# A deformable-convolution kernel whose engines follow tables of half steps, with a ring of four PSUM banks and the second pair's first convolution in the head

**Profiler page.** One profiled execution on the slowest core, in us unless ns is written; L12 is line 12 of the kernel. 1 busy time (PEld: TensorE's weight loads), 2 busy tenths in 40 slices (PEclk: granted clock), 3 DMA queues, 4 the chain that ended last, 5 costly groups with the idle time before them and its releaser, 6 DMA issues.

```text
span 197.2 us, 4601 instructions
## 1 busy us (share of the span) xinstructions
PE 161.3 (82%) x1614; PEld 116.5 (59%) x1614; DVE 105.4 (53%) x244; ACT 110.6 (56%) x246; POOL 63.5 (32%) x128
## 2 busy tenths in 40 slices
PE   7898589698999986975898995984999777999830
PEld 2363237477677764853575872663567574899620
DVE  0405487439665753496565763369365656853022
ACT  3106585537777655494668564368576747673301
POOL 8300363324344432223244441213334434442010
PEclk9999996999999999997999998899699999999995
DMA  6990250000005100000015000000005200100001
GB/s 201 263 207 0 53 147 2 2 5 0 3 19 145 40 7 3 0 0 3 0 49 134 20 7 3 0 0 0 3 2 134 70 3 3 61 2 3 3 0 60
DMA packets 11987, 8.19 MB, mean 42 GB/s; under 512 B 3116, under 2 KB 10796, under 8 KB 11960
## 3 DMA queue, kind: packets, MB, share of 16 engines
q1 hardware_dynamic: 11672, 7.57, 14.9%
q10 hardware_dynamic: 288, 0.27, 0.4%
HBM read 3.31 MB, written 0.59 MB: 20 GB/s over the span
## 4 chain that ended last, share of the span: by engine, by line
PE 60%; issue 16%; DVE 14%; ACT 7%; POOL 2%; DVEq 1%; POOLq 0%; ACTq 0%
PE vb L893 12%; PE ob L910 11%; PE ob L820 10%; PE ib L870 8%; PE xb L861 8%; PE vb L982 5%; DVE s L683 3%; DVE pos L631 3%; ACT ya L486 2%; ACT xa L505 2%; PE ob L807 2%; DVE xn L620 1%; ACT val L520 1%; PE ob L849 1%; DVE off_c L628 1%
## 5 line engine op out<-in xcount | busy, mean ns | idle before, releaser
L406 POOL TENSOR_SCALAR xa<-xa 120x384 f32<-120x384 f32 x108 | 54.8, 511 | 110.1 <-ACT xa L505 109.8
L683 DVE SCALAR_TENSOR_TENSOR s<-xa,ib 120x384 f32<-120x384 f32 x108 | 58.7, 550 | 37.4 <-PE ib L870 27.9
L505 ACT ACTIVATE xa<-xb 120x384 f32<-120x384 f32 x108 | 51.4, 485 | 32.0 <-PE xb L861 31.3
L910 PE MATMUL ob<-val,w_d 128*64 128x192 f32 x432 | 43.2, 326 | 0.7 <-issue 0.7
L861 PE MATMUL xb<-pos,soon 68*64 68x384 f16 x216 | 38.6, 343 | 3.8 <-ACT xa L505 3.3
L870 PE MATMUL ib<-ytent,soon 128*64 128x384 f16 x216 | 38.5, 340 | 1.8 <-DVE s L683 1.3
L893 PE MATMUL vb<-s,shifted 120*64 120x216 f32 (+2 forms) x352 | 36.0, 327 | 0.1
L910 PEld LDWEIGHTS ob<-val,w_d 128*64 128x64 f32 x432 | 33.7, 136 | 3.6 <-issue 1.8
L893 PEld LDWEIGHTS vb<-s,shifted 120*64 120x64 f32 x352 | 24.8, 143 | 5.7 <-ACT val L523 0.5
L820 PE MATMUL ob<-xpad,w_o 128*64 128x288 f32 x144 | 21.0, 430 | 5.2 <-ACT ya L486 3.4
L520 ACT ACTIVATE val<-vb 128x432 f32<-128x432 f32 x36 | 19.0, 529 | 9.4 <-PE vb L893 8.3
(11 more groups left out here) (72 smaller groups left out, 117.9 us busy)
## 6 DMA issues: line engine op xcount, KB each, us to landing
shifted<-blk SPq DMA_DIRECT2D x8, 192.0 KB
shifted<-blk SPq DMA_DIRECT2D x8, 144.0 KB
shifted<-blk SPq DMA_DIRECT2D x8, 96.0 KB
soon<-c_soon SPq DMA_DIRECT2D x1, 640.0 KB, 6.8
x_l<-x SPq DMA_DIRECT2D x2, 288.0 KB, 4.9
w_o<-w_off SPq DMA_DIRECT2D x2, 288.0 KB, 5.2
w_d<-w_def SPq DMA_DIRECT2D x4, 144.0 KB, 5.8
late<-c_late SPq DMA_DIRECT2D x1, 576.0 KB, 6.3
```

What stands on the lines that cost most here:

```text
L406: nc.gpsimd.tensor_scalar(v, v, 1.0, 0.0, ALU.min, ALU.max).then_inc(xu_ready, 1)
L505: nc.scalar.activation(xa[:, n % XA_BUFS, :], xb[0:SPAN, n % 2, 0:2 * UPX], ACT.Abs)\
L683: nc.vector.scalar_tensor_tensor(out=s[u % 2][:, k // 3:k // 3 + 2 * THIRD, W * k:W * (k + 1)], in0=xa[:, n % XA_BUFS, :].rearrange("q (r ...
L910: last = mm(sums[64 * i:64 * i + 64, 0:UPX], w_d[l][:, t, 64 * i:64 * i + 64], val[u % 2][:, t // 3:t // 3 + THIRD, W * t:W * (t + 1)], st ...
```

**Old kernel.**

| what | us |
|---|---|
| median of 3 runs (199.24 to 202.98) | 199.88 |
| the profiled execution | 199.1 |
| its span, from first to last instruction | 197.2 |
| TensorE busy, 1614 matmuls | 161.3 (82%) |
| ScalarE busy | 110.6 (56%) |
| VectorE busy | 105.4 (53%) |
| GpSimd busy | 63.5 (32%) |
| granted TensorE clock, mean | 0.955 |

**Computes.**

```python
x = x + _L0_conv_ref(_gn(x), w_off, b_off, w_def, b_def)
x = x + _L1_conv_ref(_gn(x), w_off, b_off, w, b, gamma, beta)

offset = conv3x3(x, w_off) + b_off                 # two numbers for each tap and pixel
py, px = base_y + ky + off_y, base_x + kx + off_x  # where each tap is read
val = bilinear(x, py, px)                          # four corners, zero outside the image
out = einsum('bckhw,ock->bohw', val, w_def) + b_def
```

**Patch.**

1. **Tables.** The plan is replaced by tables (UNIT, ROW_TENTS, LAYER, SECOND, FIRST, FINAL) that give each engine its own half step for each job. `program(engine)` sorts an engine's jobs by half step; a unit has 18. So taps, windows, spreads and quarters of split can stand between each other in another order on each engine.
2. **Ring.** ib and xb become one ring of four banks. Spreads, norm, xt, flag, y and mask spreads fill it in TensorE's order; a fill waits for the reader of the bank four fills back. Two counters, act_took and dve_took, say what each reader has taken. Only conv and the final means keep tb.
3. **Second pair.** xn and xpad exist twice. Norm and most of conv of stage 1 stand in the head, into bank sums; four of its taps and its transposes follow between the first spreads. The second pair's input is loaded ahead of soon. The idle matmuls behind conv and y are gone.
4. **Smaller.** xa has five buffers. The column spread is 13 taps ahead. The flag is loaded one step ahead of its test. The general path, which these inputs do not take, fills the ring again at its end.

```diff
-        ib = ctx.enter_context(nc.psum_tensor("ib", [128, 2, BANK], F32))
-        xb = ctx.enter_context(nc.psum_tensor("xb", [128, 2, BANK], F32))
+        ring = ctx.enter_context(nc.psum_tensor("ring", [128, RING, BANK], F32))
...
+UNIT = {
+    "x": {"PE": -26, "ACT": -26, "POOL": -22}, "s": {"PE": -22, "DVE": -22}, "windows": {"PE": (-1, 2, 4, 6)},
...
+HEAD_ACT = [("normed", 0), ("xt", (0, 0)), ("xt", (0, 1)), ("normed", 1), ("offsets", 0)] \
...
+    jobs.sort(key=lambda job: (job[0], job[1] in ("load", "test")))
...
+BY_ACT, BY_DVE = ("x", "xt", "y"), ("s", "norm", "flag", "mask")
+        def bank(name, arg):
+            return ring[:, FILL[name, arg] % RING, :]
...
             def take(name, arg):
+                if (name, arg) in FILL:
+                    r = FILL[name, arg]
+                    if r >= RING:
+                        wait_taken(pe, *IN_BANK[r - RING])
...
+            def columns(n):
+                pos_wait(pe, n // (3 * TAPS))
+                take("x", n)
+                column_spread(n).then_inc(ring_full, 1)
...
             sp.dma_start(w_o[0][:, :, :], w_off[0]).then_inc(wo_here[0], 16)
+            sp.dma_start(x_l[:, 1, :], pair_of(x, 1)).then_inc(x_here[1], 16)
             sp.dma_start(soon[:, :], c_soon).then_inc(soon_here, 16)
...
-                    idle(IDLE.get(name, 0))
```

More of the change, by code:

```diff
@@ L124 @@
-PLAN = plan()
-PE_JOBS = ("norm", "xt", "flag", "y", "mask", "final mean", "final var")
-def t_jobs():
-    jobs, ends = {}, []
-    def add(name, arg):
-        if name in PE_JOBS or (name == "conv" and arg[1] == 0):
-            jobs[name, arg] = len(jobs)
-    for part in head():
-        add(*part)
-    for g, parts in PLAN.items():
-        for part in parts:
-            add(*part)
-        if g % 27 == 26:
-            ends.append(len(jobs))
-    for part in (("final mean", 1), ("final var", 1)):
-        add(*part)
-    return jobs, ends
@@ new lines @@
+FIRST = {
+    "largest": {"DVE": -26}, "flag": {"PE": -15, "DVE": -15},
+}
+FINAL = {
+    "final mean": {"DVE": 1, "PE": 1}, "final var": {"DVE": 2, "PE": 2, "POOL": 2},
+    "final out": {"DVE": 15, "ACT": 11},
+}
+LOAD, TEST = 51, 53
+HEAD_PE = [("idle", 16), ("norm", 0), ("idle", 8), ("xt", (0, 0)), ("xt", (0, 1))] + [("conv", (0, k)) for k in range(5)] \
+    + [("norm", 1)] + [("conv", (0, k)) for k in range(5, TAPS)] + [("conv", (1, k)) for k in range(5)] + [("y", (0, 0))]
+HEAD_ACT = [("normed", 0), ("xt", (0, 0)), ("xt", (0, 1)), ("normed", 1), ("offsets", 0)] \
+    + [("split", (0, q)) for q in range(4)] + [("y", (0, 0))]
@@ L384, in _ @@
                 nc.gpsimd.memset(pos[i][:, :, :].bitcast(F32), 0.0).then_inc(cleared, 1)
[L385 removed]
+            for i in range(2):
+                nc.gpsimd.memset(xpad[i][:, :], 0.0).then_inc(cleared, 1)
             for l in range(LAYERS):
@@ L874, in products, with row_spread @@
-            def products(g):
-                u, k = divmod(g, TAPS)
-                if g < 0 or k not in CHUNK_AT:
-                    return
-                m, j = divmod(u, 3)
-                c = CHUNK_AT[k]
+                last.then_inc(ring_full, 1)
+            def row_spread(n):
+                u, k = divmod(n, TAPS)
+                for d in range(2):
+                    last = mm(bank("s", n)[64 * d:64 * d + 64, 0:2 * UPX], sel[:, k, 64 * d:64 * d + 64],
+                              ytent[u % 2][:, :, :], start=True, stop=True)
+                return last
```

546 lines of the change are left out of this document (277 added, 269 removed).

**Predicted.** TensorE's waits in its own program order bound the kernel, some paid twice through its clock. Head, stages and tail sum to 171.4 us; 1.9 outside the span, 1.5 for the clock and 0.8 to the median give 175.5, range 167 to 189.

**Effect.** New time over old: 0.878, so faster.

The changed kernel takes 175.3 us (median of 4 runs, 173.47 to 175.85) against 199.56 (4 runs, 198.97 to 202.98) for the kernel before: a ratio of 0.878, with a 95% interval of 0.872 to 0.884. The prediction was 175.5. The profiled execution of the changed kernel (175.09 us) has a span of 173.2 us, where the sum of the prediction gave 172.9 (171.4 and 1.5 for the clock). Some executions of a kernel run slower, at a lower granted clock: all ratios leave them out (the 202.98 is one), so do the medians of the experiments (one run each of e1, e9 and e12), and e1's profile is of such an execution, 189.3 us against 185.4 to 187.7 in its other runs.

The account below looks back on a forecast made before the run.

Parts of the forecast that it names:

- First windows, 28.3: Head: the first windows start at 28.3 us against 30.6 before, six microseconds (6.1) after the first s at 22.2.
- The nine steps: Head, from first s to first windows: taken at 0.67 us a step, between 0.55 and 0.80.
- Windows after 30 us: Sign against the prediction: a head that starts its windows after 30 us; 27.5 to 29 would show it right.
- Stage 0, 29.8: Stage 0: three units at 9.7 us, flags 0.2 and 0.5 for offset copies; 29.8 us against 38.8 before.
- less is lost: Rival, all units: finer placing brings a unit to 9.2 us, near its work; 169.5 us in all; 12 in 100.
- Stages 1 and 2, 39.2 and 39.5: Work of 34.8 and 35.1 us plus 4.4 of waits in each stage, against 44.3 and 46.3 before.
- the one stand of some 3 us before the mask spread: Behind the convolution in stages 1 and 2: TensorE stands 3.2 us until ScalarE's last mask copy.
- Fifth buffer and 13 ahead: Whole kernel: the fifth xa buffer costs nothing an engine's row shows, hidden in engines idle a third of the time.
- Stage 3, 25.8: Stage 3: 28.4 us less one final-mean wait (2.7 / 2) and one mask wait (7.0 / 6), so 25.8.
- The clock, +1.5: One clock fall expected somewhere, not two: 3.1 us at 0.50 costs half of itself, 1.5 us.
- The ring as a risk: Rival: spreads wait for the reader four fills back; 206 us at 1.36 a step; slower 7 in 100, unchanged another 7.
- the likeliest case: The summed forecast for the whole kernel: 175.5 us, with 168 to 182 of its own; 52 in 100.

Follow-up runs that it names:

- e1: Changed kernel with the old wait chain back: each small job waits until the one before is copied out; some y and mask spreads swap places; 187.31 us, ratio 0.940.
- e9: Changed kernel with VectorE's largest-offset reduction at half step 23 instead of 33 and its transpose and flag at 25 instead of 36 and 35; 177.3 us, ratio 0.890.
- e12: Changed kernel with the weighted-sum taps in lumps and the copies and statistics of the sums at half step 16, as in the old units' table; 179.81 us, ratio 0.899.
- e10: Changed kernel with TensorE and ScalarE handling each column spread 12 steps ahead of its unit instead of 13; 180.06 us, ratio 0.906.
- e5: Changed kernel with the old half steps in the layer's table and the tents' only, units' table new; 187.18 us, ratio 0.939.
- e3: Changed kernel with ScalarE's four mask copies of each layer given to GpSimd; 176.53 us, ratio 0.889.
- e4: Changed kernel (ring, head, two xn and xpad kept) with all tables filled to give the order of the old plan; 187.38 us, ratio 0.943.
- e6: Changed kernel with the old half steps in the units' table only, layer and tents new; 186.06 us, ratio 0.935.
- e11: Changed kernel with 10 idle matmuls instead of 16, second pair's norm behind tap 2 instead of 5, y(0, 1) chain four half steps earlier; 174.26 us, ratio 0.874.
- e8: Changed kernel with 10 instead of 16 idle matmuls ahead of the first norm; 174.31 us, ratio 0.875.

**Why the prediction came out.**

The total was right within 0.2 us, and that is luck: the terms were not that good, and their errors cancelled. In the order of the table they are +2.2, -1.1, -0.4, -0.9, +2.4, -0.4, -1.5 us, in all +0.3 of span. The last term of the sum cancelled that in turn: it put the median 0.8 above the profiled execution, where it is 0.2 above. (174.8 and 0.8 are also 175.6, not 175.5.)

- **What bounds it: right.** TensorE's program order and its waits, some of them paid twice through the clock. Of the 13.2 us that stages 1 and 2 gave, 5.0 were clock. In the experiments the share of the clock in what they lose there goes from none (e10) through a third (e5) and under half (e12) to well over half (e3, e4, e6 and e9). The prediction counted two falls; the clocks of 0.97 and 0.96 in the earlier trace rows say that stages 0 and 1 had one too.
- **First windows, 28.3: wrong, 30.5.** Two terms. The norm was taken at its 6.70 of before, but the 16 idle matmuls ended later (7.49): 0.8. That is chance and not the change: with the same head, e3's profile has the norm at 6.00 and its windows at 28.99. The nine steps were priced at 0.67, between VectorE's 0.55 and the 0.80 of before; they took 7.6 us (first s at 22.87, windows at 30.48), 0.85 each: 1.5. Five transposes, the flag and y(0, 1) stand among them, and TensorE waits for xa (0.18), s (0.44) and ytent (0.49). Which of these set the pace was not tried, but for the ytent wait in e11. The chain between them (copy of the second pair ahead of the offsets, y, ytent) was right within 0.2 us. Windows after 30 us were what the prediction itself named as a sign against it; the sign came, and the total held all the same.
- **Stage 0, 29.8: mechanism right, size 1.1 too long.** The three units take 9.8, 9.2 and 9.6 us where 9.7 was taken, and little is left of the 0.7 for flags and offset copies; the bound of 9.2 that the rival *less is lost* named was reached in one of them.
- **Stages 1 and 2, 39.2 and 39.5: right within 0.9, the form of the wait wrong.** From the end of the convolution to the mask spread 8.8 us were reckoned and 8.2 came, with the reckoned 5.3 of work in it, so 2.9 of stand for 3.5. But the one stand of some 3 us before the mask spread, released by ScalarE's mask copy, did not come. That copy does release the mask spread's weights, after 0.27 us, which delays the product by 0.15. The largest piece, 0.99, is a column spread that waits in the ring for VectorE's s. Its weights waited for ScalarE's last offset quarter, which ended at 83.21, and s ended at 83.47: the two engines are late together. By these rows relief of VectorE alone would bring some 0.3 us here and relief of ScalarE alone nothing (an estimate). e3 agrees as far as it goes. Both engines were equally full in the earlier trace rows (4.45 and 4.30 of 4.6 us); the prediction picked one for no reason in the rows.
- **Fifth buffer and 13 ahead "cost nothing": true as a cost, wrong as a value.** Column spreads 12 ahead cost 4.8 us (e10). What the fifth buffer is worth by itself was not tried.
- **Stage 3, 25.8: wrong, 28.2.** The mask wait went, and the first unit is shorter (12.2 us from 13.1), but the final mean still waits 0.86 us and the second unit grew from 8.2 to 8.9. That growth goes with the weighted and sums rows of the units' table: e12, which has these rows old and no other, has 8.4, and e4 and e6, which have them too, 8.6; e10, with only the columns old, has 9.1, and the others 8.7 (e3) or 8.9.
- **The clock, +1.5: wrong, none in the profiled execution.** Stages 0 to 3 hold 1.00. This too is partly luck. The mean clock of the profiled execution is 0.984, and 0.976 in two of the other three: 0.008 of 173 us is 1.4 us, the price of one fall of some 3 us. Where these had it was not seen. Of the head's gaps that were feared 0.66 us (ahead of 16.82) and 0.33 us (ahead of 19.80) came; the rest was filled by the second convolution.
- **The ring as a risk: not seen.** No stage shows a wait in every step, and the four-bank cycle runs at 1.00 for 134 us. The Trainium skill (TensorE: Matmul & The Clock Gate, "A second HAM failure mode: psum-queue depth-cycling") warns of it; no run here bears it out. In stages 1 and 2 each fall stood behind a stand of 0.9 us or more. The prediction's argument against it, that the quiet units paused in nearly every step, is itself misread: from 59.3 to 64.4 us the old kernel's TensorE makes no pause, and then three short ones.
- **The chance of 52 in 100 for the likeliest case** rested on a sum of independent parts. e4 to e6 show that they aren't independent: had one part of a table been off, as in each of e5, e6, e10 and e12, the time would have been 180 to 187. The upper end of 189 covers that.

**What to carry to other kernels.**

Where in-order engines share a few buffers, removing a coupling and reordering the work can each be worth little and together be worth the whole (here one to three of 13.2 us each): judge such edits by the stretch where engines are all nearly full, and try them jointly before dropping one. Price a long wait of TensorE at more than its length, because the half-speed stretch behind it cost as much again here (2.99 and 2.9 us); several short stands with work between them, 2.9 us in all, cost no clock in the profiled execution, but they are close to doing so, as the last section shows. Work moved into a head in which the engine waits anyway was nearly free: 1.9 us there or less for 8.4 behind it.

**What the runs showed of the hardware.**

- The first 16 idle matmuls, the same instructions at the same start (1.09 us), took 5.1 to 6.6 us in the twelve profiled executions that have 16 of them, so the norm behind them started anywhere from 6.00 (e3) to 7.49 us (after), with its data there at 5.4 to 5.9 (in the kernel before at 6.5). The slowest took 6.56 / 16 = 0.41 us a matmul, where eight of them behind e8's norm take 1.89 / 8 = 0.24. The clock column reads 1.00 in both places, so over these first microseconds it does not explain the pace. The Trainium skill (TensorE: Matmul & The Clock Gate, "What's actually happening") says that how many matmuls run cold at a kernel's start differs from run to run; these rows fit that, as far as the pace tells. A single profile of a head can thus be off by 1.5 us.
- Falls of the clock stood behind 2.99 us of waiting in e4, behind 2.65 in e9, and in e1 behind 1.49 us of idle time scattered over 3 us. The changed kernel's burst, with 2.9 us of stands spread over 8.2 us, had none.
- The same stands can bring a fall or none. In e12 the burst has stands of 0.16, 0.43, 0.92, 0.35 and 0.50 us in stage 1 and the same, but 0.91, in stage 2; behind the second the clock is at 0.50 from 126.4 to about 129.5, behind the first it stays at 1.00. In e3 the longest is 1.37 in stage 1, without a fall, and 1.42 in stage 2, with one. So a single profile without a fall does not show that an order is safe from it. Nor does it take a long stand: at the end of the old kernel's head the clock fell at about 29.4 us, and no stand in the 5 us ahead of it was over 0.45.
